# A two-layer mixer on eight cores: operand rows copied from SBUF to SBUF, and both query tiles in one item for the first key piece

### Which function is being tuned?

```python
q = _lora(x, Wq, Aq, Bq).reshape(B, T, H, dh).transpose(0, 2, 1, 3)     # k, v likewise
s = jnp.einsum('bhqd,bhkd->bhqk', q, k) / jnp.sqrt(jnp.float32(dh))
s = s + slopes[:, None, None] * (i - j)
s = jnp.where(j[None, None] <= i[None, None], s, NEG_INF)
out = jnp.einsum('bhqk,bhkd->bhqd', jax.nn.softmax(s, axis=-1), v)
return out.transpose(0, 2, 1, 3).reshape(B, T, E) @ Wp.T
```

### What does the change do?

The parts no longer pass through DRAM: each part goes from `parts_q` or `parts_k` straight into its rows of `qa` or `ka`, in nine transfers for each query tile or key piece, and each part as soon as it is made. Exponents become items. For the first key piece there are two items for each head, each with two key chunks and the queries of both tiles (512 or 428 columns), so that the octs of maxima of both tiles are taken in turn and both are needed for an item; for the second piece there is one item for each head (428 columns). The causal windows of chunks change from 128, 128, 86 and 44 queries to 128, 128, 86 and 86. Items start eight units later (`E_LAG`), and `values` takes both tiles at once for the first piece. Scores of masked units are written back to PSUM, where before they went to SBUF.

```diff
+OCTS = [(0, 0), (1, 0), (0, 8), (1, 8), (2, 0), (2, 8)]
+ITEMS = 2 * H + H
-FIRST_Q = [0] + [(j * P * SHARE // (SHARE - 1)) // SHARE // 2 * 2 for j in range(TP - 1)]
+FIRST_Q = [0, 0] + [(P * SHARE // (SHARE - 1)) // SHARE // 2 * 2] * (TP - 2)
...
+        E_LAG = 8
+        VALUES_AT = {(2 * QUAD * q + 9 if q < NQ else 2 * H + QUAD * (q - NQ) + 5): q for q in range(QUADS)}
+        EVAC_AT = {e + 1: q for e, q in VALUES_AT.items()}
+        PICK_AT = {e + 3: q for e, q in VALUES_AT.items()}
+        END = max(PICK_AT) + 1
...
-        SPREAD = UNITS - H + QUAD
+        SPREAD = ITEMS - 2 * QUAD
...
             def query_operands(qt):
-                sp.wait_ge(part3, 2 * qt + 1)
-                sp.dma_start(split_q[qt].rearrange("a p t -> p a t"), parts_q[:, :, rows_at(qt)]).then_inc(stored_q[qt], 16)
-                sp.wait_ge(stored_q[qt], 16)
-                for part in range(PARTS):
-                    src = split_q[qt, part].rearrange("(d h) t -> d h t", d=HD)
-                    sp.dma_start(qa[part * BLOCK:(part + 1) * BLOCK, :, rows_at(qt)],
-                                 src.unsqueeze(0).broadcast_to([PARTS, HD, H, P])).then_inc(rows_q[qt], 16)
+                for part, split in enumerate((part1, part2, part3)):
+                    sp.wait_ge(split, 2 * qt + 1)
+                    for copy in range(PARTS):
+                        row = part * BLOCK + copy * HD
+                        sp.dma_start(qa[row:row + HD, :, rows_at(qt)], parts_q[:, part, rows_at(qt)]).then_inc(rows_q[qt], 16)
 
             def key_operands(piece):
                 for part, split in enumerate((part1, part2, part3)):
                     sp.wait_ge(split, 2 * piece + 2)
-                    sp.dma_start(split_k[piece, part], parts_k[:, piece, part]).then_inc(stored_k[piece][part], 16)
-                for part in range(PARTS):
-                    sp.wait_ge(stored_k[piece][part], 16)
-                for block in range(PARTS):
-                    sp.dma_start(ka[block * BLOCK:(block + 1) * BLOCK, piece].rearrange("r h t -> r (h t)"),
-                                 split_k[piece].rearrange("a (d h) t -> (a d) (h t)", d=HD)).then_inc(rows_k[piece], 16)
+                    for block in range(PARTS):
+                        row = block * BLOCK + part * HD
+                        sp.dma_start(ka[row:row + HD, piece], parts_k[:, piece, part]).then_inc(rows_k[piece], 16)
...
-            for e in range(UNITS + 12):
-                if e == 1:
-                    split_rest(K1)
-                if e == 3:
-                    split_last(K1)
...
+            for e in range(-E_LAG, END):
+                u = FIRST_U + E_LAG + e
                 if u < UNITS:
                     maxima(u, u + 1)
...
+                if e == -E_LAG + 3:
+                    split_rest(K1)
+                if e == -E_LAG + 5:
+                    split_last(K1)
...
-            def unit_exponents(u):
+            def item_exponents(e):
+                first_pieces = e < 2 * H
+                head, piece = (e // 2, 0) if first_pieces else (e - 2 * H, 1)
                 rows = ROW_MAX + PARTS * (1 + piece)
+                for oct_ in ([2 * (head // OCT), 2 * (head // OCT) + 1] if first_pieces else [2 * QT + head // OCT]):
+                    pe.wait_ge(m_in[oct_], 16 * PARTS)
...
+                bank = e_bank(e)
+                if first_pieces:
+                    chunks = (2 * (e % 2), 2 * (e % 2) + 1)
+                    wide = WIDTH[chunks[0]] + P
+                    for i, k in enumerate(chunks):
+                        nc.tensor.matmul(bank[:, i * wide:(i + 1) * wide], ka[0:rows, 0, head, k * P:(k + 1) * P],
+                                         qa[0:rows, head, FIRST_Q[k]:QT * P], start=i == 0, stop=False)
+                    cols = mask_kq[:, AT[chunks[0]]:AT[chunks[0]] + 2 * WIDTH[chunks[0]]]
+                    last = nc.tensor.matmul(bank[:, 0:2 * wide].rearrange("p (k n) -> p k n", k=2)[:, :, 0:WIDTH[chunks[0]]], ident_bf,
+                                            cols.rearrange("p (k n) -> p k n", k=2), start=False, stop=True)
+                    last.then_inc(e_ps, 1)
+                    return
+                nc.tensor.matmul(bank[:, 0:MASKED], ident_bf, mask_kq, start=True, stop=False)
...
             def values(q):
-                n, g = q // NQ, q % NQ
-                qt, piece, causal = PASSES[n]
-                pe.wait_ge(e_ok, QUAD * (q + 1))
+                first_pieces = q < NQ
+                piece, g = (0, q) if first_pieces else (1, q - NQ)
+                pe.wait_ge(e_ok, 2 * QUAD * (q + 1) if first_pieces else 2 * H + QUAD * (g + 1))
...
-            for e in range(UNITS + 12):
-                if e < UNITS:
-                    unit_exponents(e)
...
+            for e in range(-E_LAG, END):
+                if 0 <= e < ITEMS:
+                    item_exponents(e)
+                if e in VALUES_AT:
+                    values(VALUES_AT[e])
+                if e in PICK_AT:
+                    pick_outputs(PICK_AT[e])
+                u = FIRST_U + E_LAG + e
                 if u < UNITS:
                     scores(u, u + 1)
...
-                if e in (FFN, FFN + 2):
-                    hidden((e - FFN) // 2)
...
+                if e in (-E_LAG + 5, -E_LAG + 6):
+                    hidden(e + E_LAG - 5)
...
             def exponential(u):
-                s.wait_ge(or_ok, 2 * (NT - 1))
+                s.wait_ge(or_ok, 2 * NT)
```

More of the change, by code:

```diff
@@ L46 @@
 UNITS = len(PASSES) * H
+OCTS = [(0, 0), (1, 0), (0, 8), (1, 8), (2, 0), (2, 8)]
+ITEMS = 2 * H + H
+QUADS = 2 * (H // 4)
 OCT = 8
-FIRST_Q = [0] + [(j * P * SHARE // (SHARE - 1)) // SHARE // 2 * 2 for j in range(TP - 1)]
+FIRST_Q = [0, 0] + [(P * SHARE // (SHARE - 1)) // SHARE // 2 * 2] * (TP - 2)
 WIDTH = [P - q for q in FIRST_Q]
@@ L94, in mixer_kernel @@
         QKV_BUFS = 4
-        split_q = nc.dram_tensor("split_q", [QT, PARTS, D, P], BF16, kind="Internal").ap()
-        split_k = nc.dram_tensor("split_k", [PIECES, PARTS, D, W], BF16, kind="Internal").ap()
         w_a = sb("w_a", [P, A_COLS])
@@ L187, in mixer_kernel @@
         fac = sb("fac", [P, 2, H])
-        oT = sb("oT", [P, 2, P])
+        oT = sb("oT", [P, 2, QT * P])
         rd = sb("rd", [P, H])
@@ L205, in mixer_kernel @@
         of_T = sb("of_T", [P, QT, P])
-        pr = prod[:, 0].rearrange("p b n -> p (b n)").rearrange("p (s n) -> p s n", s=2 * QUAD)
-        masked = prod[:, 1, 0].rearrange("p (s n) -> p s n", n=W)
+        pr = prod[:].rearrange("p a b n -> p (a b n)").rearrange("p (s n) -> p s n", s=2 * QUAD)
         lin = mn
@@ L224, in mixer_kernel @@
         c_acc = p_X[:, 2 * P:3 * P]
-        c_out = p_C[:, 0:H * OUT]
+        c_out = p_C[:, 0:len(PASSES) * H * OUT].rearrange("p (n c) -> p n c", n=len(PASSES))
         o_ps = p_B[:, 3 * D:4 * D]
@@ L258, in mixer_kernel @@
         kq_ps, part1, rest_ok, part2, part3 = (sem(n) for n in ("kq_ps", "part1", "rest_ok", "part2", "part3"))
-        stored_q = [sem(f"stored_q{i}") for i in range(QT)]
-        stored_k = [[sem(f"stored_k{i}_{part}") for part in range(PARTS)] for i in range(PIECES)]
         rows_q = [sem(f"rows_q{i}") for i in range(QT)]
@@ L286, in mixer_kernel @@
         FIRST_U = 14
-        FFN = 2
+        E_LAG = 8
[3 more added lines that the diff above has]
+        END = max(PICK_AT) + 1
         block = c.enter_context(nc.Block())
@@ L336, in wait_bank, with unit, e_bank, item_quad @@
                     eng.wait_ge(mp_ok, PARTS * (j + 1))
-        SPREAD = UNITS - H + QUAD
-        def e_bank(u):
-            return m_bank[u % 2] if u < SPREAD else (m_bank + s_bank)[u % 4]
+        def unit(u):
+            n, lo = OCTS[u // OCT]
+            return n, lo + u % OCT
+        SPREAD = ITEMS - 2 * QUAD
+        def e_bank(e):
+            return m_bank[e % 2] if e < SPREAD else (m_bank + s_bank)[e % 4]
+        def item_quad(e):
+            return e // (2 * QUAD) if e < 2 * H else (e - 2 * H) // QUAD + NQ
+        def item_cols(e):
+            if e >= 2 * H:
+                return MASKED
+            return sum(WIDTH[k] + P for k in (2 * (e % 2), 2 * (e % 2) + 1))
+        def probabilities(e):
+            head, at = (e // 2, e % 2 * BANK) if e < 2 * H else (e - 2 * H, 0)
+            return pr[:, head % (2 * QUAD), at:at + item_cols(e)]
         @block.sync
@@ L378, in key_operands @@
                     sp.wait_ge(split, 2 * piece + 2)
-                    sp.dma_start(split_k[piece, part], parts_k[:, piece, part]).then_inc(stored_k[piece][part], 16)
-                for part in range(PARTS):
-                    sp.wait_ge(stored_k[piece][part], 16)
-                for block in range(PARTS):
-                    sp.dma_start(ka[block * BLOCK:(block + 1) * BLOCK, piece].rearrange("r h t -> r (h t)"),
-                                 split_k[piece].rearrange("a (d h) t -> (a d) (h t)", d=HD)).then_inc(rows_k[piece], 16)
+                    for block in range(PARTS):
```

(158 more changed lines are left out.)

### Where does the old version spend its time?

How to read it: one execution, slowest core, us unless ns; L and a number is a source line. 1 busy time by engine, 2 the same in 40 slices (tenths; PEclk the granted TensorE clock), 3 DMA queues, 4 the chain that set the end, 5 groups by cost and what they waited for, 6 DMA issues and landing times.

```text
span 215.8 us, 3597 instructions; the slowest of 8 cores (209.7 to 215.8 us)
## 1 busy us (share of the span) xinstructions
PE 160.4 (74%) x1101; PEld 107.5 (50%) x1101; DVE 138.6 (64%) x392; ACT 92.6 (43%) x275; POOL 86.4 (40%) x63
## 2 busy tenths in 40 slices
PE   0468995999798888964973717769088979898772
PEld 0225873797674657742540211335066766556661
DVE  3363989696989888887963858573175566654102
ACT  2125514205463647646775013243632554443450
POOL 8269257599999999949120020000020000000000
PEclk9999998899999999999688555696676988757995
DMA  4499000000000000001356100016300000000000
GB/s 109 111 251 186 6 0 3 0 0 2 0 0 3 0 3 0 0 15 25 107 119 122 37 20 1 28 49 137 83 3 1 3 1 6 1 3 0 16 3 12
DMA packets 7846, 7.90 MB, mean 37 GB/s; under 512 B 4527, under 2 KB 7280, under 8 KB 7672
## 3 DMA queue, kind: packets, MB, share of 16 engines
q1 hardware_dynamic: 7252, 7.11, 14.4%
q10 hardware_dynamic: 576, 0.56, 1.1%
HBM read 6.51 MB, written 1.11 MB: 35 GB/s over the span
## 4 chain that ended last, share of the span: by engine, by line
PE 26%; POOL 25%; DVE 17%; DMA 13%; issue 12%; SPq 2%; ACT 2%; ACTq 0%; DVEq 0%; POOLq 0%
POOL prod L1544 13%; POOL prod L1535 9%; PE p_F L1139 5%; PE p_S L1091 5%; DMA qa<-mpart 4%; DMA ka<-split_k 4%; DMA b_qkv<-in_b_qkv 3%; DVE prod L707 2%; PE p_M L1120 2%; PE p_C L1149 2%; PE p_C L1014 2%; DMA split_k<-parts_k 2%; POOL rstd L1554 1%; PE p_S L912 1%; PE p_M L1117 1%
## 5 line engine op out<-in xcount | busy, mean ns | idle before, releaser
L1544 POOL TENSOR_TENSOR prod<-att,qkv 128x1024 f32<-128x1024 f32 x16 | 37.8, 2386 | 8.6 <-ACT att L1311 8.6
L1412 ACT ACTIVATE prod<-p_M 128x386 f32<-128x386 f32 (+1 forms) x42 | 22.1, 536 | 34.5 <-PE p_M L1120 34.1
L707 DVE CUSTOM_DVE_ANT_0 prod<-p_S,masks 128x512 f32<-128x512 f32 x32 | 21.3, 687 | 17.9 <-PE p_S L1091 17.6
L1014 PE MATMUL p_C<-prod,w_a 128*128 128x256 f32 x128 | 31.7, 392 | 0.3 <-DVE att L525 0.3
L1535 POOL TENSOR_TENSOR prod<-qkv 128x1024 f32<-128x1024 f32 x16 | 30.6, 1935 | 1.3 <-DVE qkv L513 1.3
L1091 PE MATMUL p_S<-ka,qa 75*128 75x512 bf16 x48 | 23.1, 490 | 6.1 <-DVE m L707 2.2
L1014 PEld LDWEIGHTS p_C<-prod,w_a 128*128 128x128 f32 x128 | 24.0, 197 | 4.1 <-issue 1.0
L541 DVE TENSOR_REDUCE p_B<-prod 128x64 f32<-128x1024 f32 x16 | 19.5, 1216 | 1.1 <-POOL prod L1544 1.1
L710 DVE TENSOR_REDUCE m<-p_S 128x1 f32<-128x512 f32 x16 | 10.8, 684 | 14.6 <-PE p_S L1091 14.6
L1120 PEld LDWEIGHTS p_M<-qa,ka 78*128 78x128 bf16 (+1 forms) x168 | 15.1, 112 | 8.5 <-issue 5.7
L1369 ACT ACTIVATE em<-p_M,ge 128x128 f32<-128x128 f32 x64 | 18.5, 504 | 1.4 <-issue 1.4
(11 more groups left out here) (213 smaller groups left out, 306.7 us busy)
## 6 DMA issues: line engine op xcount, KB each, us to landing
ka<-split_k SPq DMA_DIRECT2D x6, 384.0 KB
w_c<-in_w_c SPq DMA_DIRECT2D x1, 768.0 KB
split_k<-parts_k SPq DMA_DIRECT2D x6, 128.0 KB, 1.7
w_b<-in_w_b SPq DMA_DIRECT2D x1, 644.0 KB
qa<-split_q SPq DMA_DIRECT2D x6, 96.0 KB
x_sb<-in_x SPq DMA_DIRECT2D x1, 384.0 KB, 7.8
b_ffn<-in_b_ffn SPq DMA_DIRECT2D x1, 320.0 KB
ka<-in_k_rows SPq DMA_DIRECT2D x1, 288.0 KB
```

The costliest lines, as they stand in the source:

```text
L707: nc.vector.tensor_tensor_reduce(masked[:, u % 2, :], unit_bank(u), mask_qk, 1.0, LOWEST, ALU.add, ALU.max, dst).then_inc(s_max, 1)
L1014: last = nc.tensor.matmul(c_sc.rearrange("p (h g) -> p h g", g=H), ident, products[:, d], start=(d == 0), stop=(d == HD - 1))
L1412: nc.scalar.activation(pr[:, u % (2 * QUAD), 0:wide], e_bank(u)[:, 0:wide], ACT.Exp).then_inc(e_ok, 1)
L1544: nc.gpsimd.tensor_tensor(prod[:, t % 2, 1, part * HALF:(part + 1) * HALF].rearrange("p (h d g) -> p h d g", g=H, d=HD), w.unsqueeze(2).br ...
```

### What were the times without the change?

| what | before |
|---|---|
| time, median of 3 runs | 221.29 us (217.89 to 224.42) |
| profiled execution: its own time | 217.56 us |
| profiled execution: span of the slowest core (4) | 215.8 us |
| spans of the eight cores | 209.7 to 215.8 us |
| granted clock, cores 0 to 3 / 4 to 7 | 0.875 / 0.857 |
| PE, DVE, ACT, POOL busy | 160.4, 138.6, 92.6, 86.4 us |

### Faster or slower?

Slower: a run takes 4.1% more time than it did.

The changed kernel takes 227.66 us (median of 4 runs, 226.16 to 228.55), the kernel before 220.16 us in the same session (217.89 to 224.42): a ratio of 1.041, with a 95% interval of 1.030 to 1.053. It is slower. The profiled execution took 228.55 us, with a span of 226.8 us on its slowest core, 0, and granted clocks of 0.820 to 0.843.

What follows compares the result with a forecast made beforehand. The prediction took TensorE to bound the long middle, with late key rows on the path before it. Terms of minus 3, about 0, plus 2 and minus 3.5 gave about 4.5 us less: 216.8 us, range 209 to 222.5.

Steps and rivals of the forecast that it cites:

- Key rows of the first piece come 3 us earlier: Last layer, key piece 0: rows sent part by part from SBUF arrive before TensorE is free at about 115.5, saving some 3 us.
- The first item (the first piece of exponents) starts at 148 to 150: Exponents of heads 8 to 15: shorter queue for maxima rows, start eight units later, some 7 us before 22 units stood finished.
- Eight items move to the end for 7.5 us: End of the last layer: eight items with values, 0.93 us each, cost 7.5 us, nearly cancelling the earlier first item.
- Wider windows cost 2 us: TensorE's long middle: causal windows of 428 instead of 386 columns add some 8% of columns, about 2 us.
- fewer loads and a denser start return 3.5: TensorE: keys loaded once per first-piece head, fewer instructions, less idling at the lower clock return 3 to 4 us.
- The other side: Slow 1 KB pieces into eight partitions, first item about 156, eight end items paid, about 226 us; slower by over 2%: 0.10.

### Why was the prediction wrong?

I forecast 216.8 us, with a range of 209 to 222.5; it was 227.66 us. The main cause: the copies that bring a key piece from SBUF to SBUF land on 8 partitions each and run at about half the DMA share, 57 GB/s, so the second key piece takes 20.7 us; the maxima rows that the first item needs (the negative row maxima of the second eight units) stand behind it in the queue, and TensorE idles for 12.2 us, from 150.7 to 162.9. With only these maxima rows moved ahead in the queue, the changed kernel took 217.34 us, and its first item followed the scores at once; with the same bytes in the same number of copies, eight of nine onto 16 partitions, it took 217.52 us, and TensorE waited 5.0 us there.

Point by point:

- *Key rows of the first piece come 3 us earlier.* Wrong. They came 2.4 us later, at 121.1 instead of 118.7, on the slowest cores; in the mean of the eight cores the first scores start 2.0 us later (120.5 instead of 118.6). I had counted a store of 1.68 us that falls away and parts that leave sooner, and took it that the same bytes need no more time. The DMA engines moved 59 GB/s for all of 108.7 to 121.0, against 135 GB/s in 109.2 to 118.7 before. The DMA rate, and not the bytes, was the term to price. Even with copies onto 16 partitions the first scores started only 1.2 us earlier than before (117.4 in the mean); on the slowest core the chain then has other work of the first layer ahead of them, and no key rows, so 3 us were not to be had there.
- *The first item (the first piece of exponents) starts at 148 to 150.* This is the step that failed. TensorE was there in time, at 150.7, of which 2.4 us are the late first key rows. But I let the wait of the maxima rows behind the second key piece shorten "to what follows the last part", which takes the first two parts as landed when the third is made. They were not: the first copies were issued at 140.0, the third part was made at 146.3, and at 57 GB/s only some 0.36 MB of 1.18 MB had moved by then. The start was 12.9 us later than 150, and 6.8 us later than before, where I had it 7 us earlier.
- *Eight items move to the end for 7.5 us.* Right: from the last unit of scores to the end it is 26.3 instead of 19.0 us, 7.3 us more.
- *Wider windows cost 2 us, fewer loads and a denser start return 3.5.* The middle stretch, from the first item to the last unit of scores, became 3.1 us shorter, where I had a net of 1.5. But the start brought nothing at the clock: the granted clock was 0.50, the 1.2 GHz level, all the way from 120 to 170, through the lead-in without exponents and the wait, where the kernel before had 0.83 in 140 to 150, with exponents beside its scores. Which of the two terms was mis-sized is not shown.
- *The other side.* The prediction named it: slow 1 KB pieces on eight partitions, the first item at about 156, some 226 us, and gave slower by over 2% one chance in ten. Outcome and place were right and the reason half so: the pieces were not slow in themselves, since onto 16 partitions the same pieces moved at 122 GB/s. That its 226 us came so near the 227.66 is in part luck, for the first item began 6.9 us later than it said.

Neither half of the change is innocent. With the joint items alone (operands through DRAM) the kernel took 222.65 us, 2.1% more than before (0.6% to 3.6%), and its first item waited 8.3 us for the same rows on the slowest core. With the new copies alone, a single execution took 223.97 us, and the maxima rows took 13.1 us to land instead of 7.8. Together they made 4.1%. And the 217.34 us of the order alone is close to the forecast of 216.8, but for another sum: the key rows are as late there as in the changed kernel.

### What carries over to other kernels?

Price a rerouted transfer by the number of partitions on its narrower side too, not by its bytes alone: here a copy onto 8 partitions kept the DMA engines at a share of about one half. When a change lets more wait for one small transfer, look at what stands ahead of it in its queue; here the order of issue decided between 4% slower and 1% faster, and won 1.6% in the kernel before as well. The "issue" of 12 us in the chain of waits, beside idle engines and a busy DMA, was a wait for a transfer that the view could not name: it went when the transfer was moved ahead.

### What did the runs show of the hardware?

- Copies of 128 KB from 128 partitions onto 8 partitions ran at a DMA share of 0.49 to 0.59 and 57 to 60 GB/s; onto 16 partitions three of them were over in about 2.9 us, some 135 GB/s, and the next ran at 122 GB/s. In that same kernel the one copy still on 8 partitions ran at 59 GB/s.
- The issue of one such copy held SyncE's queue for 0.61 us (median of 18), whether onto 8 or 16 partitions, against 0.36 to 0.41 us (median, by core) for a gather of the same operand from DRAM, so that nine of them take 5.5 us to issue even when nothing is waited for.
- Small transfers of 2 KB, issued behind the key copies, landed only once these had drained: 13.1 us after their issue in the kernel with the new copies alone. The Trainium skill, in "DMA: Bandwidth & Descriptors", section "Queues, rings and completion order", has each DMA engine take its descriptors in ring order, which is what this looks like.
